# A causal block on eight cores: 144 tokens projected in one sum, a halved first job, new programs and warm-ups

**Profiler page.** One profiled execution on the slowest core, in us unless ns is written; L12 is line 12 of the kernel. 1 busy time (PEld: TensorE's weight loads), 2 busy tenths in 40 slices (PEclk: granted clock), 3 DMA queues, 4 the chain that ended last, 5 costly groups with the idle time before them and its releaser, 6 DMA issues.

```text
span 195.6 us, 3988 instructions; the slowest of 8 cores (192.1 to 195.6 us)
## 1 busy us (share of the span) xinstructions
PE 187.4 (96%) x1087; PEld 153.5 (78%) x1087; DVE 153.7 (79%) x473; ACT 119.6 (61%) x293; POOL 89.9 (46%) x139
## 2 busy tenths in 40 slices
PE   7799995999999999999999999999999999999994
PEld 2377765788888888788888887889998888899953
DVE  0586888799988978999989986969689968648662
ACT  3357772246598868755367657586679258768423
POOL 6269744022466276432365325334363227756310
PEclk9999998899999999999999999999999999999999
DMA  4980000000000000000000000000000000000000
GB/s 72 328 278 12 7 0 0 0 7 0 0 5 8 0 0 3 0 0 7 0 0 0 0 3 0 9 7 3 2 0 3 0 2 0 3 0 2 3 0 27
DMA packets 2352, 3.88 MB, mean 20 GB/s; under 512 B 750, under 2 KB 1692, under 8 KB 2076
## 3 DMA queue, kind: packets, MB, share of 16 engines
q1 hardware_dynamic: 2332, 3.63, 6.2%
HBM read 3.35 MB, written 0.13 MB: 18 GB/s over the span
## 4 chain that ended last, share of the span: by engine, by line
PE 89%; DVE 3%; DMA 2%; issue 2%; ACT 1%; POOL 1%; POOLq 0%; SPq 0%
PE ps L575 9%; PE ps L599 9%; PE ps L614 9%; PE ps L610 9%; PE ps L611 9%; PE ps L601 9%; PE ps L600 9%; PE ps L563 6%; PE ps L628 5%; PE ps L522 3%; PE ps L529 3%; PE ps L489 3%; PE ps L517 3%; PE ps L553 2%; DMA xk<-x_slab 2%
## 5 line engine op out<-in xcount | busy, mean ns | idle before, releaser
L1005 POOL TENSOR_TENSOR p_parts<-prob,p_parts 128x192 fp32r<-128x192 f32 (+9 forms) x88 | 59.8, 682 | 70.0 <-ACT p_parts L735 69.3
L734 ACT ACTIVATE prob<-ps 128x512 f32<-128x512 f32 (+8 forms) x88 | 46.2, 525 | 36.1 <-PE ps L601 14.6
L869 DVE TENSOR_REDUCE most<-ps 128x1 f32<-128x512 f32 (+3 forms) x86 | 51.6, 612 | 5.9 <-PE ps L575 4.4
L735 ACT ACTIVATE p_parts<-ps 128x512 fp32r<-128x512 f32 (+8 forms) x88 | 46.2, 525 | 0.0
L895 DVE TENSOR_TENSOR p_parts<-prob,p_parts 128x320 fp32r<-128x320 f32 (+8 forms) x76 | 32.9, 447 | 10.1 <-ACT p_parts L735 9.8
L599 PE MATMUL ps<-qh,xh 128*128 128x512 f32 (+8 forms) x88 | 32.2, 366 | 0.0
L610 PE MATMUL ps<-p_parts,vh 128*128 128x512 f32 (+8 forms) x88 | 31.8, 362 | 0.0
L611 PE MATMUL ps<-p_parts,vl 128*128 128x512 f32 (+8 forms) x88 | 31.3, 356 | 0.0
L614 PE MATMUL ps<-p_parts,vh 128*128 128x512 f32 (+8 forms) x88 | 31.3, 355 | 0.0
L601 PE MATMUL ps<-ql,xh 128*128 128x512 f32 (+8 forms) x88 | 31.2, 355 | 0.0
L600 PE MATMUL ps<-qh,xl 128*128 128x512 f32 (+8 forms) x88 | 31.1, 354 | 0.0
(11 more groups left out here) (118 smaller groups left out, 267.7 us busy)
## 6 DMA issues: line engine op xcount, KB each, us to landing
wqk<-w_qk SPq DMA_DIRECT2D x1, 1024.0 KB, 9.6
wvo<-w_vo SPq DMA_DIRECT2D x1, 1024.0 KB, 11.6
xk<-x_slab SPq DMA_DIRECT2D x3, 256.0 KB, 5.0
xk<-x_slab SPq DMA_DIRECT2D x2, 128.0 KB, 3.3
xo<-xk SPq DMA_DIRECT2D x16, 8.0 KB
wf<-w_ffn SPq DMA_DIRECT2D x1, 192.0 KB, 4.2
y<-xo SPq DMA_DIRECT2D x2, 64.0 KB, 1.6
qh<-mrow SPq DMA_DIRECT2D x7, 2.0 KB
```

The source lines that it names most:

```text
L734: act.activation(prob[:, n % NE, off:end], bank, ACT.Exp, scale=SCALE)
L735: act.activation(ph[:, n % NP, off:end], bank, ACT.Exp, scale=SCALE).then_inc(s_ex, 1)
L869: dve.tensor_reduce(most[:, m % 2, tile, part:part + 1], ps[:, mx_bank((step, n)), 0:keys], AX.X, ALU.max).then_inc(s_rd, 1)
L1005: pool.tensor_tensor(pl[tile], prob[whole], ph[tile].bitcast(F32), ALU.subtract).then_inc(s_pp, 1)
```

**Old kernel.**

| | before |
|---|---|
| median of 3 runs (range) | 196.73 us (195.75 to 197.41) |
| span of the profiled execution, slowest core | 195.6 us |
| spans of the 8 cores | 192.1 to 195.6 us |
| TensorE (PE) matmul busy | 187.4 us (96%), 1087 instructions |
| VectorE (DVE) busy | 153.7 us (79%) |
| ScalarE (ACT) busy | 119.6 us (61%) |
| GpSimd (POOL) busy | 89.9 us (46%) |
| PE's share of the chain that ended last | 89% |

**Reference program.**

```python
x = x + 0.5 * ffn(layernorm(x), W_r, W_k, W_v, mu_r, mu_k)
x = x + attn(layernorm(x), w_q, w_k, w_v, w_o)        # 16 heads of 64, causal, softmax
x = x + 0.5 * ffn(layernorm(x), W_r, W_k, W_v, mu_r, mu_k)

def ffn(x, W_r, W_k, W_v, mu_r, mu_k):
    x_prev = x shifted by one token, zeros first
    xr = mu_r * x + (1 - mu_r) * x_prev
    xk = mu_k * x + (1 - mu_k) * x_prev
    return sigmoid(xr @ W_r.T) * (square(relu(xk @ W_k.T)) @ W_v.T)
```

**Modification.** The first 128 own tokens and the 16 tokens before runs are projected together. For each of their five groups the sum of the weights of every head (row 0 of the weighted sums) goes by DMA to 16 partitions, VectorE inverts it, a DMA writes it to a line in DRAM, another spreads the line over 128 partitions, and VectorE multiplies the weighted sums by it. TensorE then takes `fo` of each head as the stationary operand and the 144 tokens as the moving one, sums all 16 heads in one bank (four steps `early`), and transposes the result back (`back`). The other 128 own tokens are projected as before, with the reciprocal as a step of its own. The first job is normalised and transposed in two halves, the mixing weights are prepared in two steps, the end jobs add the epsilon on VectorE and let the first product of K start after one copy, and all programs have a new order. The bf16 warm-up products are now in 13 groups.

```diff
...
-WARM = [15, 2, 3, 6, 4, 3, 11, 2, 3, 3, 3, 3]
+WARM = [13, 2, 3, 4, 3, 3, 4, 3, 2, 2, 3, 2, 2]
...
+FIRST_BANK = 7
...
+EARLY = [m for m, g in enumerate(GROUPS) if g == JOINED or g[1] <= HR]
+EARLY_TOKENS = HR * OWN + NB
+EARLY_PARTS = 4
+EARLY_BANK = 7
...
+        warm warm warm warm warm warm T1 warm K R T1 V K R V T1 G T1 warm T2 G Q K R Q V T2 Q K piece
...
+        scores av oproj av scores scores oproj av av scores scores av av early early scores scores early
+        scores av scores av av scores av early scores av back scores av av av av av oproj oproj oproj
+        oproj warm T1 K warm warm V warm R T1 warm K R V
...
+        first whiten first whiten stats.a stats.a scale.a shift stats.a update stats.b shift update
...
+        row row sums row sums own row sums row row own line sums line line spread spread line spread own
+        row spread sums own line row spread out out
...
+        lines = nc.dram_tensor("lines", (len(EARLY), H * 2 * OWN), F32, kind="Internal").ap()
...
+                elif step == "sums":
+                    sp.wait_ge(s_z, EARLY[n] + 1)
+                    sp.dma_start(den_h[:, n, 0:early_width(n)], zq[0:1, :, early_tokens(n)]).then_inc(d_den[n], 16)
+                elif step == "line":
+                    sp.wait_ge(s_inv, n + 1)
+                    width = early_width(n)
+                    line = lines[n, 0:H * width].rearrange("(h t) -> h t", t=width)
+                    sp.dma_start(line, inv_h[:, n, 0:width]).then_inc(d_inv[n], 16)
+                elif step == "spread":
+                    sp.wait_ge(d_inv[n], 16)
+                    wait(sp, s_norm, n - 1)
+                    width = H * early_width(n)
+                    sp.dma_start(inv_all[:, n % 2, 0:width], lines[n, 0:width].partition_broadcast(C))\
+                        .then_inc(d_all[n], 16)
...
+                    if n == 0:
+                        pe.wait_ge(s_xn0, 1)
+                        for i in range(2):
+                            mm = pe.transpose(bank[:, i * TB:i * TB + TB], xn[:, 0, i, :], ident[:, :])
+                        mm.then_inc(s_t10, 1)
+                        bank = take(FIRST_BANK, s_xT, 1)
...
+                        pe.wait_ge(s_mix, 1 if step == "K" else 2)
...
+                            if n in END_JOBS and i == 1:
+                                pe.wait_ge(s_xb, n - END_JOBS[0] + 1)
...
+                elif step == "early":
+                    per = H // EARLY_PARTS
+                    if n == 0:
+                        take(EARLY_BANK, s_eo, 1)
+                        pe.wait_ge(s_Mev, FOLDS)
+                        pe.wait_ge(s_norm, len(EARLY))
+                    for h in range(per * n, per * n + per):
+                        mm = pe.matmul(ps[:, EARLY_BANK, 0:EARLY_TOKENS], fo[:, h, 0:C], zq[:, h, :],
+                                       start=h == 0, stop=h == H - 1)
+                    if n == EARLY_PARTS - 1:
+                        mm.then_inc(s_ep, 1)
+                elif step == "back":
+                    bank = take(EARLY_BANK, s_early, 2)
+                    pe.wait_ge(s_eo, 1)
+                    pe.transpose(bank[:, 0:C], eo[:, 0:HR * OWN], ident[:, :])
+                    pe.transpose(bank[0:NB, C:2 * C], eo[:, HR * OWN:EARLY_TOKENS], ident[:, :]).then_inc(s_eb, 1)
                 elif step == "oproj":
-                    t = OP_TILES[n // OP_USES]
-                    heads = op_heads(n)
-                    bank = take(op_bank(n), s_acc, SUMS * (n // OP_USES) + heads[-1] + 1)
-                    if n == LAST_TILE_START:
+                    heads = OP_HEADS[n]
...
-                        left = ze[:, h:h + TB // NB, :].rearrange("c h r -> c (h r)") if t == 2 else zo[:, t, h, :]
-                        mm = pe.matmul(bank[0:left.shape[1], i * MW:(i + 1) * MW], left, fo[:, h, :],
-                                       start=True, stop=True)
+                        mm = pe.matmul(bank[:, i * MW:(i + 1) * MW], zo[:, h, :], fo[:, h, :], start=True, stop=True)
...
+                    if n in END_JOBS:
+                        dve.wait_ge(s_mv[kind], n + 1)
+                        for i in range(len(tiles)):
+                            rows = tiles[i][0].shape[0]
+                            mm = dve.tensor_scalar(ve[0:rows, k, n, i:i + 1], mv[0:rows, k, n, i, 1:2], EPS, None, ALU.add)
+                        mm.then_inc(s_ve[kind], 1)
...
+                elif step == "first":
+                    dve.wait_ge(d_half[n], 16)
+                    for i in (2 * n, 2 * n + 1):
+                        mm = dve.bn_stats(bn[:, 0, 0, i, :], xk[:, i, :])
+                    mm.then_inc(*((s_bn["a"], 1) if n else (s_bn0, 1)))
+                    dve.wait_ge(s_bn["a"] if n else s_bn0, 1)
+                    for i in (2 * n, 2 * n + 1):
+                        mm = dve.bn_aggr(mv[:, 0, 0, i, :], bn[:, 0, 0, i, :])
+                    mm.then_inc(*((s_mv["a"], 1) if n else (s_mv0, 1)))
+                elif step == "whiten":
+                    dve.wait_ge(s_rs["a"] if n else s_rs0, 1)
+                    for i in (2 * n, 2 * n + 1):
+                        mm = dve.tensor_scalar(xn[:, 0, i, :], xk[:, i, :], mv[:, 0, 0, i, 0:1], rs[:, 0, 0, i:i + 1],
+                                               ALU.subtract, ALU.mult)
+                    mm.then_inc(*((s_xn["a"], 1) if n else (s_xn0, 1)))
...
+                elif step == "inverse":
+                    dve.wait_ge(d_den[n], 16)
+                    width = early_width(n)
+                    if GROUPS[EARLY[n]] == JOINED:
+                        dve.tensor_scalar(den_h[:, n, 0:width], den_h[:, n, 0:width], TINY, None, ALU.max)\
+                            .then_inc(s_some, 1)
+                        dve.wait_ge(s_some, 1)
+                    dve.reciprocal(inv_h[:, n, 0:width], den_h[:, n, 0:width]).then_inc(s_inv, 1)
+                elif step == "divide":
+                    dve.wait_ge(d_all[n], 16)
+                    width = early_width(n)
+                    z = zq[:, :, early_tokens(n)]
+                    by = inv_all[:, n % 2, 0:H * width].rearrange("c (h t) -> c h t", t=width)
+                    dve.tensor_tensor(z, z, by, ALU.mult).then_inc(s_norm, 1)
+                elif step == "early":
+                    dve.wait_ge(s_eb, 1)
+                    for job in KEY_JOBS:
+                        dve.wait_ge(d_own[job], 16 * (KEY_BLOCKS[job][1] - KEY_BLOCKS[job][0] + 1))
+                    dve.tensor_tensor(xo[:, 0, :], xo[:, 0, :], ps[:, EARLY_BANK, 0:C], ALU.add).then_inc(s_early, 1)
+                    dve.tensor_tensor(xe[:, :], xe[:, :], ps[0:NB, EARLY_BANK, C:2 * C], ALU.add).then_inc(s_early, 1)
+                elif step == "recip":
+                    heads = OP_HEADS[n]
+                    sums = ps[:, op_bank(n), 0:len(heads) * MW].rearrange("p (h m) -> p h m", m=MW)[:, :, C]
+                    dve.wait_ge(s_op, n + 1)
+                    dve.reciprocal(rz[:, heads[0]:heads[-1] + 1], sums).then_inc(s_rz, 1)
...
+                if step == "power":
+                    half = slice(2 * n, 2 * n + 2)
+                    pool.wait_ge(s_mv["a"] if n else s_mv0, 1)
+                    pool.tensor_scalar(ve[:, 0, 0, half], mv[:, 0, 0, half, 1], EPS, None, ALU.add)\
+                        .then_inc(*((s_ve["a"], 1) if n else (s_ve0, 1)))
+                    pool.wait_ge(s_ve["a"] if n else s_ve0, 1)
+                    pool.tensor_tensor(rs[:, 0, 0, half], ve[:, 0, 0, half], minus_half[:, half], ALU.pow)\
+                        .then_inc(*((s_rs["a"], 1) if n else (s_rs0, 1)))
...
```

More of the change, by code:

```diff
@@ L133 @@
 FOLDS = 2
+FIRST_BANK = 7
 OP_HEADS = [range(0, 3), range(3, 6), range(6, 8), range(8, 10), range(10, 13), range(13, 16)]
 OP_USES = len(OP_HEADS)
-LAST_TILE_START = 3 * OP_USES - sum(heads[0] >= HH for heads in OP_HEADS)
-OP_TILES = (0, 2, 1)
+LAST_HEADS_START = sum(heads[0] < HH for heads in OP_HEADS)
+EARLY = [m for m, g in enumerate(GROUPS) if g == JOINED or g[1] <= HR]
+EARLY_TOKENS = HR * OWN + NB
+EARLY_PARTS = 4
+EARLY_BANK = 7
 PROGRAMS = {
     "pe": """
[L145 to L162, removed]
@@ new lines @@
+        warm warm warm warm warm warm T1 warm K R T1 V K R V T1 G T1 warm T2 G Q K R Q V T2 Q K piece
+        piece Q piece piece R V Q row piece Q piece T2 piece scores scores piece M piece piece av row av
+        piece piece M piece piece scores scores T2 piece scores piece av piece Q piece Q row av piece
+        scores Q piece Q piece scores piece scores piece scores Q av piece Q av scores row scores scores
+        av piece piece av av piece piece scores piece av piece scores piece piece av scores av piece
@@ new lines @@
+        piece scores scores piece av av piece piece scores scores row scores av piece piece av av piece
+        scores piece scores scores piece piece av av piece piece av scores piece scores scores piece av
```

(122 more changed lines are left out.)

79 lines of the change are left out of this document (47 added, 32 removed).

**Estimate beforehand.** The prediction took TensorE to bound the kernel. Projection 3.1, start 0.7, warm-ups 1.2 and end chain 0.3 us sum to 5.3 us off 196.7, so 191.4 us, between 188.8 and 194.8.

**Outcome.** The kernel now needs 3.5% less time.

The kernel after takes 190.28 us (median of 6 runs, 189.08 to 191.0), the kernel before 197.45 us (six executions) in the same comparison; the ratio is 0.9646, with a 95% interval of 0.9593 to 0.970.

The account below looks back on a forecast made before the run.

Parts of the forecast that it names:

- The work of the projection: Projection on TensorE: two of three tiles become one pass of 144 columns, 11.9 us falling to 8.8, 3.1 us off.
- Work taken from a saturated TensorE shortens the kernel, as long as the new order keeps it fed: TensorE, busy throughout 60 to 100 and 140 to 165 us: removed work shortens the kernel if it stays fed; premise, no size.
- The start: First job's aggregating, power and scaling in a row: halves take about half of the first and third off, 0.7 us.
- The warm-ups: Group of 11 products on the chain at 37 us, 2.37 us, is gone; partly filled a wait, so 1.2 us off.
- the rival that I named: TensorE's clock, without warm-ups at 30 to 36 us, falls to half speed for 14 us: costs 7 us, ends about 198.4.
- The end chain: End of the kernel: a shorter end chain takes 0.3 us off.
- The transfers through DRAM: Transfers through DRAM for the early projection: they have tens of microseconds and should be hidden.

**Why the prediction came out right in time and not in all its terms.**

**The main cause.** The forecast was 191.4 us and the kernel took 190.28. The largest part of the gain is the one-pass projection of 144 tokens, together with an order of the programs that gives it room. With the old projection put back into the new order, the kernel took 195.38 us against 190.79 of the kernel after and 197.64 of the kernel before: 4.6 of 6.9 us. The rest, a ratio of 0.9896 to before, is the new order with its fewer warm-ups. But neither part is an amount that stands by itself: the early projection alone in the old order gave a ratio of 1.0001 (0.9956 to 1.0047).

**The work of the projection: right.** I put the removed work at 3.1 us: 64 products of 129 columns at 0.124 us against 32 of 144 columns at 0.138 and the way back. The 32 new ones are busy for 4.41 us (4.4 forecast) and each of the two products of the way back for 0.27 (0.4 forecast for both), and these two overlap, so 7.9 less 4.7 is about 3.3 us.

**"Work taken from a saturated TensorE shortens the kernel, as long as the new order keeps it fed": the condition was the whole matter, and I gave it no number.** In the old order the early projection alone saved the same work and gained nothing: 1.9 of the 3.3 us came back as waits for VectorE, 1.2 us between 85 and 120 us and 0.7 us between 160 and 170; the other 1.4 us do not show as idle time, and their place stays open. VectorE was busy 92% of the time between 85 and 120 us in that kernel and 90% in the kernel before, but 90% also in the kernel after, where TensorE never waits there: what differs is the order. In the new order the old projection costs more than its work, 4.4 us of the attention stretch (137.8 us against 133.4), as 1.1 us of waits came with it (at 85 to 100 and 160 to 170 us, in the placement that I chose). A better placement of it was not tried, so of the 4.6 us only the 3.3 of work are sure to be the projection's own.

**The start: missed.** I took 0.7 us off for the halved first job. The first product of K came at 10.1 us before and at 10.4 after (medians of eight cores). With the job whole again the new kernel took 187.6 us on four cores with full clock beside 187.3 of after. The timelines show why the halves brought nothing against the kernel before. First the scaling of the whole job there (core 4), then the two halves of after (core 4) with GpSimd's work beside the second:

```profile
6.83 1.12 DVE L797 TENSOR_SCALAR xn<-xk,mv,rs 128x128 f32<-128x128 f32 x4 [1.48 <-POOL rs L960]
```

```profile
4.39 0.73 POOL L1071 TENSOR_TENSOR rs<-ve,minus_half 128x2 f32<-128x2 f32 x1
...
5.16 0.60 DVE L900 TENSOR_SCALAR xn<-xk,mv,rs 128x128 f32<-128x128 f32 x2 [1.18 <-POOL rs L1071]
...
5.68 0.48 DVE L890 BATCH_NORM_STATS2 bn<-xk 128x6 f32<-128x128 f32 x2
...
6.83 0.72 POOL L1071 TENSOR_TENSOR rs<-ve,minus_half 128x2 f32<-128x2 f32 x1
...
7.50 0.32 POOL L1109 MEMSET mask_k<- 128x272 f32 x1
7.59 1.31 DVE L900 TENSOR_SCALAR xn<-xk,mv,rs 128x128 f32<-128x128 f32 x2 [1.15 <-POOL rs L1071]
7.78 1.04 POOL L1110 IOTA zo<- 128x1024 f32 x1
...
8.99 0.38 PE L540 MATMUL ps<-ident,xn 128*128 128x128 f32 x2
```

The statistics of the second half stand in VectorE's program behind the scaling of the first, which waits for the power. Half a power is not half as long (0.72 us against 1.04 for the whole). And the second half was scaled in 1.31 us, where two tiles took 0.60 in the first half and four took 1.12 before: the new order has GpSimd build its masks in just that time (memory set, iota, selections), and with the job whole in the new order the four tiles beside that same work took 1.98 us. That GpSimd's work is the cause is a reading of the timelines; no run moved it alone. So the whole job was ready at 7.9 us before (median of eight cores) and the second half at 8.9 after, as the whole job was in the new order. The first half, ready at 5.8 us, also finds TensorE in warm-up products until 9.15 us, of which there are now 28 ahead of the first transposition, not 20 (the chain of core 4):

```profile
1.30 7.85 PE ps L532 x28
9.15 0.22 PE ps L540 x2
9.37 0.22 PE ps L548 x2
9.59 0.86 PE ps L532 x4
10.45 1.72 PE ps L572 x4
```

So it is these products that the first product of K waited for on this core. The same 28 took 7.5 to 8.5 us on the cores of this execution and 7.6 to 9.1 in a second one, which fits its later first scores (42.7 us and not 41.5). A kernel with fewer of them was not run.

**The warm-ups: right in direction, too small in size, and tied to the order.** I counted 1.2 us for the groups of 3 and 11 products ahead of the first maxima, since part of them only filled a wait. In the old order that was so: with them left out, TensorE waited for VectorE in their place, 2.0 us on five cores and 3.0 on three, where the products had taken 3.0. In the new order 14 products put back cost 2.2 us or a little more of their 3.0. But the change moved warm-ups as well as dropping them: 35 products stand ahead of the first maxima and not 44, eight more than before at the start.

**The clock: the rival that I named occurs, in another size and also elsewhere.** I had put a fall of the clock, once the warm-ups are gone, at 7 us. Leaving them out of the old order made the median core of the less disturbed die 1.2 us slower (193.8 to 195.0 us) and the kernel 204.38 us beside 202.33, as TensorE waited around 36 us and its clock was granted at 0.52 to 0.72 there. The kernel after had no such fall in its two comparisons: none of its 80 core spans had a mean clock under 0.995, nor of 32 with the old projection in the new order, against 29 of 104 of before. That does not hold on every chip. On another one the kernel after with its first job whole had such a mean on 20 of 24 core spans of one die, and with 14 warm-up products put back on 24 of 24, against 4 of 28 of before. There the granted clock was 0.84 from 18 to 36 us while TensorE was busy 17.7 of the 18 us, so waits do not account for it, and its cause stays open.

By "TensorE: Matmul & The Clock Gate", section "What's actually happening", of the Trainium skill, activity of TensorE releases a throttle, with two states, 1.2 and 2.4 GHz. By that rule a stretch with a mean of 0.52 is nearly all at 1.2 GHz, and one with 0.72 is a mixture. The stretches that follow waits agree with it as far as means can; the 0.84 of a TensorE that was busy throughout is not accounted for by it.

**The first scores: not forecast.** I gave the new order no term. The first scores came at 46.3 us before and at 41.5 after (42.7 in a second execution). Of the 4.8 us, 2.7 lie ahead of the first negated maximum; its transposition then follows after 0.6 us and not 3.6, and 0.8 us of that are lost again between the transposition and the scores. With the old projection in the new order the first scores came 4.1 us sooner than before, but the attention stretch was 2.8 us longer, with TensorE busy 1.0 us more and idle 1.8 us (core 4; before it was never idle there). So the new order with the old projection gains 1.7 us on full-clock cores (193.7 to 192.0), and 2.3 us in the time of the slowest core (197.64 to 195.38), as no clock falls there.

**The end chain: 0.3 us forecast, 0.1 measured** (12.2 to 12.1 us from the last product with the values to the end).

**The transfers through DRAM: right, hidden.** The last division ended at 159.7 us and the early sum began at 165.1. A transfer of the sums, 1 to 2 KB, landed after 1.7 us, and a spread over 128 partitions, 256 KB, after 4.9. By "DMA: Bandwidth & Descriptors", section "Anatomy of one DMA — SWDGE (gpsimd) path", of the Trainium skill, a transfer on GpSimd's path has a fixed cost of about 2.0 us, most of it for the receipt that the last byte has landed. The 1.7 us here, of transfers that SyncE issued, are near that figure; what they consist of no run here shows.

That the total was near, 5.3 us forecast and 6.9 measured, is in part luck. By place, I had 1.9 us ahead of the first scores where 4.8 came (3.6 by the second execution), 3.1 us in the attention where 1.6 came, and 0.3 us at the end where 0.1 came, so that two misses ran against each other.

**What to carry to other kernels.**

A busy share of 100% on the limiting engine does not say how much can be taken off it. Here the saved work came back as waits for VectorE, which was busy 92% in that stretch, and it did not come back in another order, with VectorE at 90%: so the share of the next engine is a warning and not an answer, and the order must be made anew with the change. Measure such a change in both orders: here the change alone was worth nothing, the order alone 1%, and both together 3.4%. When a fixed program of steps ends a stage with a short serial chain (maximum, transposition, first scores), look for independent work that stands inside the chain. And when a step on such a chain is moved, see what the other engines do beside it: here the second half of a job was scaled in twice the time of the first.

**What the runs showed of the hardware.**

- A power on GpSimd took 1.04 us for four columns and 0.73 for two, so two halves take 1.45 us together.
- A scaling of two 128x128 tiles on VectorE took 0.60 us with GpSimd idle and 1.31 us beside its memory set, iota and selections; four tiles took 1.12 and 1.98 us.
- With the warm-ups out of the old order, the stretch from 36 to 42 us had a granted clock of 0.52 (1.2 GHz nearly throughout) on one core and 0.72 on another, with TensorE busy 4.3 and 4.6 us of it. In the new order with the first job whole it was 0.84 from 18 to 36 us (core 0), with TensorE busy 17.7 us of the 18.
- Cores of before with a mean clock of 0.991 had a median span of 195.2 us, the full-clock cores 193.7; as the slowest of eight cores sets the time, an order without such falls gains more in the time than in the median span. Which order has the falls differed between the chips.
- An fp32 product of 144 columns costs 0.138 us of busy time beside 0.124 for 129, about in proportion to the columns (two such products for each head).
